# Moving two blocks of work earlier in program order: the transposes of the normalised input, and the products with the carried state

**Trace summary.** One profiled execution on the slowest core, in us unless ns is written; L12 is line 12 of the kernel. 1 busy time (PEld: TensorE's weight loads), 2 busy tenths in 40 slices (PEclk: granted clock), 3 DMA queues, 4 the chain that ended last, 5 costly groups with the idle time before them and its releaser, 6 DMA issues.

```text
span 13171.1 us, 108659 instructions; the slowest of 8 cores (13051.7 to 13171.1 us)
## 1 busy us (share of the span) xinstructions
PE 6349.0 (48%) x34568; PEld 3237.1 (25%) x34568; DVE 5571.4 (42%) x12623; ACT 1450.1 (11%) x2419; POOL 183.3 (1%) x300
## 2 busy tenths in 40 slices
PE   0254453634536346463554536355363544536355
PEld 0032231312313123131322313122131322313122
DVE  2543434444243452434534344452534534344452
ACT  0010111101011010110101111010110101111010
POOL 1000000000000000000000000000000000000000
PEclk9866666665666656565666766657575676766657
DMA  7202011110211102011020111102011020111102
GB/s 216 73 26 71 20 56 54 35 59 17 68 42 46 51 14 87 23 52 49 23 75 21 56 54 35 60 16 85 24 53 48 21 79 21 56 54 37 59 16 77
DMA packets 841055, 668.23 MB, mean 51 GB/s; under 512 B 425165, under 2 KB 777550, under 8 KB 840494
## 3 DMA queue, kind: packets, MB, share of 16 engines
q1 hardware_dynamic: 819886, 596.50, 15.4%
q0 software_dynamic: 20608, 64.77, 1.3%
HBM read 596.41 MB, written 60.82 MB: 50 GB/s over the span
## 4 chain that ended last, share of the span: by engine, by line
PE 39%; DVE 33%; issue 9%; DMA 9%; ACT 8%; DVEq 1%; ACTq 0%; SPq 0%; POOL 0%; POOLq 0%
PE pb L1126 9%; PE pb L718 7%; DVE cacc L746 6%; DMA rg_w<-w_b 4%; PE pb L1113 3%; DVE A_sb L941 2%; PE pb L945 2%; PE pb L1269 2%; ACT prebuf L731 2%; PE pb L1338 2%; PE pb L700 2%; DVE cacc L1059 1%; DVEq L109 1%; PE pb L959 1%; PE pb L954 1%
## 5 line engine op out<-in xcount | busy, mean ns | idle before, releaser
L718 PE MATMUL pb<-xn_fm,rg_w 128*128 128x512 bf16 x3072 | 1132.7, 538 | 75.7 <-DMA rg_w<-wv_b 71.2
L1152 DVE TENSOR_SCALAR slab<-pb,w_b 16x512 f32<-16x512 f32 x16 | 11.8, 738 | 2286.3 <-PE pb L1147 2286.3
L700 PE MATMUL pb<-q2b,c_sel 128*32 128x512 bf16 x256 | 149.8, 585 | 1399.3 <-DVE prebuf L728 1399.3
L679 PE MATMUL pb<-c_idb,q2b 128*128 128x128 bf16 x512 | 64.8, 307 | 1380.0 <-DVE q2b L676 1380.0
L734 DVE COPY phal<-prebuf 128x16 bf16<-128x16 bf16 x384 | 66.0, 172 | 1504.2 <-ACT prebuf L731 1504.2
L1259 PE MATMUL pb<-c_idb,aq_tb 128*128 128x128 bf16 x512 | 64.8, 307 | 1076.2 <-DVE aq_tb L1249 1076.2
L718 PEld LDWEIGHTS pb<-xn_fm,rg_w 128*128 128x128 bf16 x3072 | 357.9, 126 | 763.6 <-issue 672.6
L945 PE MATMUL pb<-c_idb,A_sb 128*128 128x128 bf16 x1536 | 224.4, 300 | 654.2 <-DVE A_sb L941 654.2
L1113 PE MATMUL pb<-v_fm,rg_w 128*128 128x128 bf16 x8192 | 515.9, 229 | 39.1 <-DMA rg_w<-w_b 38.2
L1126 PE MATMUL pb<-k_fm,rg_w 128*128 128x512 bf16 x2048 | 508.3, 408 | 29.3 <-DMA rg_w<-w_b 28.1
L1113 PEld LDWEIGHTS pb<-v_fm,rg_w 128*128 128x128 bf16 x8192 | 500.6, 103 | 71.6 <-issue 68.4
(11 more groups left out here) (237 smaller groups left out, 11588.3 us busy)
## 6 DMA issues: line engine op xcount, KB each, us to landing
rg_w<-w_b SPq DMA_DIRECT2D x512, 512.0 KB, 3.9
xbuf<-x SPq DMA_DIRECT2D x192, 512.0 KB, 4.7
xbuf<-w_t SPq DMA_DIRECT2D x64, 512.0 KB, 4.9
rg_w<-wq_b SPq DMA_DIRECT2D x128, 256.0 KB, 2.9
rg_wo<-wo_b SPq DMA_DIRECT2D x64, 512.0 KB, 5.5
rg_w<-wk_b SPq DMA_DIRECT2D x128, 256.0 KB, 2.9
rg_w<-wv_b SPq DMA_DIRECT2D x128, 256.0 KB, 2.9
rg_wo<-wft_b SPq DMA_DIRECT2D x64, 512.0 KB, 4.6
```

What stands on the lines that cost most here:

```text
L700: E("tensor", lambda t, l=lhsT, r=rhs, st=st_: t.matmul(pb[7][0:32, :], l, r, start=st, stop=False, skip_group_check=True), reads=reads, w ...
L718: E("tensor", lambda t, sl=wslot, kc=kc, bk=bk: t.matmul(pb[bk][:], sb["rg_w"][:, sl, 128 * kc:128 * kc + 128], xfm[:, kc, :, :].rearrange ...
```

**Starting point.**

| | before |
|---|---|
| time, median of 2 runs | 13128.67 us |
| profiled execution: its own time | 13172.64 us |
| span of its slowest core (spans of all cores) | 13171.1 us (13051.7 to 13171.1) |
| TensorE matmul busy | 6349.0 us (48%) |
| TensorE weight loads busy | 3237.1 us (25%) |
| VectorE busy | 5571.4 us (42%) |
| ScalarE busy | 1450.1 us (11%) |
| DMA, mean | 51 GB/s |
| chain that ended last, by engine | PE 39%, DVE 33%, issue 9%, DMA 9%, ACT 8% |

**Reference program.**

```
xn = layernorm(x)                                  # feeds both branches
# FFN branch
a_scale = max(|xn|) + 1e-8
a_quant = round(clip(xn / a_scale * 127, -128, 127))
ffn = (a_quant @ ternary(weight).T) * (w_scale * a_scale / 127)
# attention branch
q, k, v = silu(causal_conv(xn @ W_q)), silu(...W_k), silu(...W_v)
q, k = l2norm(q), l2norm(k); beta = sigmoid(xn @ W_b)
# delta rule, chunk by chunk, with a state S for each sequence and head
att = (I - lower(-(kb @ k.T)))^-1                  # triangular inverse
u, w = att @ (v * beta), att @ kb
u_adj = u - w @ S
o = q @ S + causal(q @ k.T) @ u_adj
S = S + k.T @ u_adj
# then two causal FIRs of v, a gating network, RMS norm and W_o
return x + attention + ffn
```

**Patch.** Two blocks are emitted earlier; no instruction is added, taken away or altered. In the layer norm, the bf16 cast of the normalised tile, its eight transposes and the copy to xn_fm now come before the quantising steps instead of between them and the transposes of the quantised tile. In the delta rule, the four VectorE products v times beta (vb_sb) and the sixteen state matmuls of a head (k and q by S16) now come before the six inversion levels instead of behind them. The diff, each moved block shown once in its new place:

```diff
@@ layer norm, for each sequence, behind the normalisation
                 E("vector", lambda v, xb=xb: v.tensor_scalar(
                     sb["xn_tm"][:], xb, ln[:, 2:3], ln[:, 6:7], OP.subtract, OP.mult),
                   reads=[res(f"xbuf{xslot}"), res("lnc")], writes=[res("xn_tm")])
+                xn16 = sb["q2b"][:].rearrange("p a b -> p (a b)")
+                E("vector", lambda v, xn16=xn16: v.tensor_copy(xn16, sb["xn_tm"][:]),
+                  reads=[res("xn_tm")], writes=[res("q2b")])
+                for c8 in range(8):
+                    E("tensor", lambda t, c8=c8, xn16=xn16: t.transpose(
+                        pb[2][:, 128 * c8:128 * c8 + 128],
+                        xn16[:, 128 * c8:128 * c8 + 128], sb["c_idb"][:]),
+                      reads=[res("q2b"), res("c_idb")], writes=[PR[2]])
+                E("vector", lambda v, s=s: v.tensor_copy(
+                    xfm[:, :, s, :], pb[2][:].rearrange("p (c t) -> p c t", c=8)),
+                  reads=[PR[2]], writes=[res("xn_fm")])
                 E("vector", lambda v: v.reduce_max(ln[:, 7:8], sb["xn_tm"][:], axis=AX.X,
                                                    apply_absolute_value=True),
                   reads=[res("xn_tm")], writes=[res("lnc")])
...
@@ behind the last quantising step
                 E("vector", lambda v: v.tensor_scalar(
                     sb["aq_tb"][:], sb["aq_tb"][:], -1.0, None, OP.add),
                   reads=[res("aq_tb")], writes=[res("aq_tb")])
-                xn16 = sb["q2b"][:].rearrange("p a b -> p (a b)")
-                E("vector", lambda v, xn16=xn16: v.tensor_copy(xn16, sb["xn_tm"][:]),
-                  reads=[res("xn_tm")], writes=[res("q2b")])
-                for c8 in range(8):
...
@@ delta rule, for each head, behind the Gram matrices
+                for s in range(NSEQ):
+                    bk = pxof[s]
+                    E("vector", lambda v, s=s, h=h: v.tensor_scalar(
+                        sb["vb_sb"][:, s, :], sb["v_tm"][:, s, 256 * h:256 * h + 256],
+                        stt[:, s, 12 + h:13 + h], None, OP.mult),
+                      reads=[res("v_tm"), res("stats")], writes=[res("vb_sb")])
+                    for ki, kc in enumerate(kcs):
+                        E("tensor", lambda t, kc=kc, s=s, ki=ki, h=h, bk=bk: t.matmul(
+                            pb[bk][:, 0:256], kfm[:, kc, s, :],
+                            sb["S16"][:, s * 4 + h, 256 * ki:256 * ki + 256],
+                            start=(ki == 0), stop=False, skip_group_check=True),
+                          reads=[res("k_fm"), res("S16")], writes=[PR[bk]])
+                        E("tensor", lambda t, kc=kc, s=s, ki=ki, h=h, bk=bk: t.matmul(
+                            pb[bk][:, 256:512], qfm[:, kc, s, :],
+                            sb["S16"][:, s * 4 + h, 256 * ki:256 * ki + 256],
+                            start=False, stop=False, skip_group_check=True),
+                          reads=[res("q_fm"), res("S16")], writes=[PR[bk]])
                 for lev in range(6):
                     for s in range(NSEQ):
...
@@ behind the sixth level
-                for s in range(NSEQ):
-                    bk = pxof[s]
-                    E("vector", lambda v, s=s, h=h: v.tensor_scalar(
-                        sb["vb_sb"][:, s, :], sb["v_tm"][:, s, 256 * h:256 * h + 256],
-                        stt[:, s, 12 + h:13 + h], None, OP.mult),
-                      reads=[res("v_tm"), res("stats")], writes=[res("vb_sb")])
...
```

**Outcome.** New time over old: 1.0051, so slower.

The kernel takes 13206.52 us, median of 13 runs, against 13143.87 us of 12 runs before: ratio 1.0051, 95% interval 1.0033 to 1.0068. The change makes it slower by about half a per cent, some 63 us. In some executions the cores of one die get a lower TensorE clock and take longer; the ratios are taken without them, so a ratio need not be the quotient of the two medians beside it.

What follows compares the result with a forecast made beforehand. The prediction took the end to be set by a chain in which TensorE and VectorE wait for each other in program order. It summed 13128.67 + 58 (layer norm) + 58 (heads) to about 13245 us, range 13140 to 13350 us.

Steps and rivals of the forecast that it cites:

- the heads: Delta rule heads: 1.9 us saved against 2.8 us added, net +0.9 us in each of 64 heads, +58 us.
- layer norm term: Layer norm: VectorE waits in full for both transpose sets, 3.6 us more in each of 16 groups, +58 us.
- That exception: Layer norm, fourth sequence of a group: only some 0.3 us more, since the projections don't wait for its second copy.
- Sixteen state matmuls gone from behind the levels: Heads, behind the levels: first product with P_sb could start at about 1592.95 instead of 1594.85, 1.9 us saved a head.
- State matmuls ahead of level 0: Heads, before level 0: sixteen matmuls take 3.4 us and hide only the 0.55 us wait for B_sb, +2.8 us a head.
- The clock: TensorE in heads: tail probably loses 2.4 GHz, about 1 us a head; first levels may regain as much; counted zero.
- The way to the other side: Heads: longer matmul run keeps 2.4 GHz through several levels, some 3 us a head, 192 us off, about 13050 us.

**Why the prediction was right, and which of its terms were off.**

The forecast was 13245 us, slower by 0.9%, within 13140 to 13350 us and most likely within 2% of before. Measured were 13206.52 us, ratio 1.0051 (1.0033 to 1.0068): the direction and the range hold, but the rise was forecast at 116 us and measured at 63. Half of the forecast rise was put on the heads and was hardly there; that the direction came out rests on the layer norm term. Part of the closeness is luck: the forecast started from 13128.67 us, the median of two runs, and twelve gave 13143.87 us, which took 15 us off the miss.

**The main cause is the layer norm.** VectorE paces that stage. In it TensorE transposes two tiles of each sequence, the normalised and the quantised one, and VectorE copies both results out. Before, VectorE waited once in full for TensorE: the second set of transposes ran while it copied the first one out, and the two waits ahead of the copies summed to 91.8 us. With the first set moved ahead of the quantising steps, each copy stands directly behind its own transposes and waits 1.26 or 1.27 us, 161.8 us in sum, and the stage grew from 1115.5 to 1182.7 us. With this move alone the kernel's time was 1.007 of before (1.0039 to 1.0101), with the layer norm at 1183.7 us. With the other move alone, in the heads, it was 1.000 (0.9977 to 1.0022). And with cast and transposes early but the copy left in its old place, the stage fell to 1058.3 us and the ratio to 0.9956 (0.9925 to 0.9987): the wait, then 42.8 us, is the cause, not the earlier work.

**Layer norm term: forecast +58 us, measured +67 us.** I took 1.1 us more for three sequences of a group and 0.3 us for the fourth, since the projections do not wait for its second copy. That exception was wrong. The kernel emits the first matmuls of the projections behind the second transposes, and in the timeline they start there, directly behind them. Measured are 1.08 us more for each of the first three sequences and 0.97 us for the fourth, 67.2 us / 16 = 4.2 us a group.

**Sixteen state matmuls gone from behind the levels (a head's keys and queries by the carried state): forecast -1.9 us a head, measured -122.9 us / 64 = -1.9 us.** The first product with the inverse P_sb now follows the cast of P_sb and one step on VectorE.

**State matmuls ahead of level 0: forecast +2.8 us a head, measured 165.7 us / 64 = +2.6 us.** They run in 3.4 us, from start to start 0.21 us at the granted clock of 0.50 (1.2 GHz). Some 0.8 us of that fell where TensorE had waited before, and the forecast counted only the wait of 0.55 us for B_sb there. The Trainium skill, page "TensorE: Matmul & The Clock Gate", Part 1, puts back-to-back matmuls at that clock at the number of columns divided by 1.2 GHz, which gives an estimate of 0.213 us for 256 columns; the trace agrees.

**The clock: forecast zero, measured -36 us.** This is the step that failed most. The forecast expected the tail to lose the full clock (2.4 GHz) and the first levels to win about as much. The tail of a head, the short steps that used to follow the state matmuls, had been granted 0.737 on average and is now granted 0.500, which cost 52.1 us, 0.8 us a head, where the forecast had about 1 us. The clock of the six inversion levels rose from 0.500 to 0.590, which gave back 87.8 us, 1.4 us a head, mostly in the first three. That this is the clock and not the order can be read from the changed kernel itself: in the 68 of 512 heads whose levels stayed at 0.50 they took 28.11 us, as before. The 2.4 GHz lasted no longer in the new place: 302 us of the levels after, 326 us of the tails before. But each microsecond of it was worth more, 0.29 us against 0.16. The likely reason is that a level is denser in matmuls: it has 16 and 2 of the FIR, most of them on the path, whereas each step of the tail has one or two between waits for the other engines. That reason is read from the timeline and was not tested by itself. That the state matmuls bring the clock was tested: in a kernel that leaves them out, with the v times beta products still early, the levels were granted 0.500 and so was the tail.

So the heads, forecast at +58 us, came to +7 us: 165.7 - 87.8 - 122.9 + 52.1. With that half alone the ratio was 1.000. The difference of 51 us is 36 us of clock, 13 us because the matmuls ahead of level 0 cost 2.6 and not 2.8 us a head, and rounding.

**The way to the other side** (the clock stays at 2.4 GHz through several levels, some 3 us a head, 13050 us) had the right mechanism at less than half its size: the pitch of levels 0, 1 and 2 fell by 0.61, 0.49 and 0.25 us, that of levels 3 and 4 stayed at 4.06 us.

**What stays open.** The gate network, which the change does not touch, took 1873 us before and 1843 us after as a mean of eight cores. Within one execution of the same code it lies between 1818 and 1917 us on the eight cores, a spread larger than the whole effect of the change. It goes with the clock: the core with 1818 us had 106 us of the stage at a granted clock of 0.8125, one with 1911 us had 970 us. What brings that clock to one core or execution more than to another, no run here shows.

**What to carry to other kernels.**

When a helper engine's result is copied out by the engine that paces the stage, start the helper's work early, but leave the copy where something else runs beside it: moving both together turned a hidden wait into an exposed one of 1.1 us a sequence, moving the start alone gained 0.4%. A block moved out of one gap of a chain needs a gap as long in its new place; here sixteen matmuls of 3.4 us went from a place where taking them away gave 1.9 us to one where they cost 2.6 us. Before costing such a move on TensorE, look at the granted clock in the stretch behind the block in both places, since a burst of matmuls may be paying for the speed of what follows.

**What the runs showed of the hardware.**

A burst of matmuls sped up mostly what came behind it. The sixteen state matmuls of a head ran almost wholly at a granted clock of 0.50 in their new place (0.51 on average), and the 4.8 us behind them, in the head shown, were granted 0.86. In their old place, straight behind the matmuls of the last level, they had 0.66 on average, with 0.21 us from start to start at 0.50 and 0.11 us at 1.00. As an average over all heads the clock was 0.89 and 0.91 in the first two stretches of 2 us each from the start of level 0, then 0.76, 0.61 and 0.54, and 0.50 until the head's end. The Trainium skill, page "TensorE: Matmul & The Clock Gate", Part 1, says that the activity gate has only two settings, half and full. In the levels the trace agrees but for 11 us at 0.8125: 1398 us are at 0.50 and 302 us at 1.00, so the averages between are mixtures over time and heads. The trace as a whole has 0.8125 as a third value, the largest part of it in the gate network.

In the kernel that leaves out 1024 matmuls of 256 columns altogether the time was still 0.9983 of before (0.9964 to 1.0002): with them went the full clock of the levels and the tail, and with them went what had hidden VectorE's v times beta products, 1.46 us in each head, of which 0.80 us then lengthened level 0.
